# A fused recurrence and expert kernel: ScalarE normalises the next group's first rows ahead of the exponentials instead of behind them

## The edit

In the loop over pairs of ScalarE's first phase, for the first pair of a group (`i == 0`) the two normalisations of the next group's first two tiles move from behind `exps(g)`, `norm_sd` and `states_high` to ahead of `exps(g)`. For the second pair (`i == 1`) nothing moves. No instruction is added or removed, and the waits inside `normalise` (the statistics, the scatters of four groups before, in group 0 the stores of zeros) move with it.

```diff
@@ -1136,13 +1136,15 @@
                     gates(p + 1)
                     take_logits(p + 1)
                 if i == 0:
+                    if g < GROUPS - 1:
+                        normalise(g + 1, range(2))
                     exps(g)
                     if g in (0, 2, 6, 10):
                         norm_sd(norm_chunk(g + 2))
                 if has_next:
                     states_high(p + 1, 1 - i)
-                if g < GROUPS - 1:
-                    normalise(g + 1, range(2 * i, 2 * i + 2))
+                if i == 1 and g < GROUPS - 1:
+                    normalise(g + 1, range(2, 4))
                 if p > 0:
                     take_z(p - 1)
                 act_high(p)
```

## The computation

```python
xn = layernorm(x)                                    # 8192 tokens x 256

# branch 1: a gated recurrence over the 2048 tokens of each sequence, 8 states
combined = xn @ W_in + b_in                          # 256 + 8 columns
gate = sigmoid(combined @ W_g + b_g)
state[t] = gate[t] * state[t-1] + (1 - gate[t]) * combined[t, 256:]
s = concat([combined[:, :256], state]) @ W_out + b_out

# branch 2: mixture of 32 experts, 4 of them for each token, and a shared expert
scores = softmax(xn @ wg.T)                          # 32 columns
keep the best 4 of 8 groups of experts, then the best 4 experts; w = their scores / their sum
cap = 1280 tokens for each expert; a token beyond it is dropped
y = sum over chosen e: w[e] * ((silu(xn @ w1[e]) * (xn @ w3[e])) @ w2[e])
z = (silu(xn @ sw1) * (xn @ sw3)) @ sw2

out = x + s * silu(y + z)
```

## The kernel as it stood

| | |
|---|---|
| time, median of 3 runs | 1094.47 us (1092.63 to 1099.79) |
| the profiled execution: time, span | 1092.08 us, 1090.2 us |
| PE / DVE / ACT / POOL busy | 89% / 73% / 53% / 67% of the span |
| mean granted TensorE clock | 0.965 of full speed |
| chain that ended last, by engine | PE 65%, DVE 9%, POOL 8%, issue 7%, ACT 7%, DMA 2% |
| of it, `slot_rows` scatters on POOL (L679) | 7% |
| `slot_rows` scatters x256 on POOL | 1000 ns mean, 256.0 us busy |
| ACT, all `rows` normalisations (L1014), in 60 to 320 us | x52, 594 ns mean |
| last of the 18 stores of zeros to `slot_rows` (SyncE) | issued at 26.3 us; issue to landing 7.8 / 9.9 / 12.2 us (min / median / max) |
| ScalarE, first `rows` of group 1 (L1014) | start at 39.83 us |

### Its profile

One profiled execution on the slowest core, in us unless ns is written; L12 is line 12 of the kernel. 1 busy time (PEld: TensorE's weight loads), 2 busy tenths in 40 slices (PEclk: granted clock), 3 DMA queues, 4 the chain that ended last, 5 costly groups with the idle time before them and its releaser, 6 DMA issues.

```text
span 1090.2 us, 29588 instructions
## 1 busy us (share of the span) xinstructions
PE 968.0 (89%) x7998; PEld 940.4 (86%) x7998; DVE 794.0 (73%) x2551; ACT 583.1 (53%) x1114; POOL 733.5 (67%) x571
## 2 busy tenths in 40 slices
PE   6778988989888888999999999999999999999910
PEld 4777887878877888999999999999999999999910
DVE  5778888887787756667666776677767776777787
ACT  4768888787885433434444444444444444444442
POOL 1067777777777767767776766666776767767745
PEclk9889999999999999999999999999999999999955
DMA  9933344433444878777887797788788797888699
GB/s 285 304 134 129 139 145 144 145 140 139 145 144 161 268 188 158 161 150 155 164 171 148 145 197 155 148 171 184 155 153 187 148 191 161 180 179 150 114 284 361
DMA packets 169412, 190.20 MB, mean 174 GB/s; under 512 B 19545, under 2 KB 161154, under 8 KB 169346
## 3 DMA queue, kind: packets, MB, share of 16 engines
q1 hardware_dynamic: 115408, 117.91, 35.7%
q0 software_dynamic: 53312, 71.50, 35.6%
q10 hardware_dynamic: 626, 0.01, 0.0%
HBM read 87.21 MB, written 105.79 MB: 177 GB/s over the span
## 4 chain that ended last, share of the span: by engine, by line
PE 65%; DVE 9%; POOL 8%; issue 7%; ACT 7%; DMA 2%; DVEq 0%; POOLq 0%; ACTq 0%; SPq 0%
PE h L781 12%; PE h L783 12%; PE h L782 12%; POOL slot_rows L679 7%; PE yb L799 6%; PE yb L801 6%; PE yb L800 6%; PE xt L765 6%; DVE s_all L1645 2%; DVE s_all L1642 2%; DMA y_sum<-y_more,y_idx 1%; ACT rows L1014 1%; DVE act L1323 1%; POOL y_sum L650 1%; DVE raw L1332 1%
## 5 line engine op out<-in xcount | busy, mean ns | idle before, releaser
L650 POOL DMA_INDIRECT y_sum<-y_more,y_idx x220 | 351.5, 1598 | 188.8 <-issue 137.3
L781 PE MATMUL h<-xh,w_hl 128*128 (+1 forms) x1392 | 410.5, 295 | 3.1 <-DVE xl L1317 1.9
L783 PE MATMUL h<-xl,w_hl 128*128 (+1 forms) x1392 | 395.0, 284 | 0.0
L782 PE MATMUL h<-xh,w_hl 128*128 (+1 forms) x1392 | 394.0, 283 | 0.0
L679 POOL DMA_INDIRECT slot_rows<-rows,dest_idx x256 | 256.0, 1000 | 111.0 <-issue 69.8
L1087 ACT ACTIVATE acth<-act 128x512 fp32r<-128x512 f32 x174 | 109.7, 631 | 327.0 <-PE yb L801 308.5
L781 PEld LDWEIGHTS h<-xh,w_hl 128*128 128x128 f32 x1392 | 265.1, 190 | 5.1 <-issue 4.0
L782 PEld LDWEIGHTS h<-xh,w_hl 128*128 128x128 f32 x1392 | 265.4, 191 | 0.0
L783 PEld LDWEIGHTS h<-xl,w_hl 128*128 128x128 f32 x1392 | 265.2, 191 | 0.0
L1327 DVE TENSOR_TENSOR actl<-act,acth 128x512 fp32r<-128x512 f32 x174 | 120.5, 693 | 178.8 <-ACT acth L1087 178.6
L799 PE MATMUL yb<-w_hl,acth 128*128 128x256 f32 x696 | 197.5, 284 | 12.1 <-DVE y_more L1581 7.4
(11 more groups left out here) (215 smaller groups left out, 1391.5 us busy)
## 6 DMA issues: line engine op xcount, KB each, us to landing
rows<-slot_rows SPq DMA_DIRECT2D x143, 289.0 KB, 4.8
raw<-L_ffn_w SPq DMA_DIRECT2D x99, 256.0 KB
slot_rows<-rows SPq DMA_DIRECT2D x47, 289.0 KB, 9.9
x_all<-L_attn_x SPq DMA_DIRECT2D x16, 512.0 KB, 6.5
out<-s_all SPq DMA_DIRECT2D x32, 256.0 KB, 6.3
y_sum<-yw SPq DMA_DIRECT2D x31, 256.0 KB
slot_rows<-rows,dest_idx POOLq DMA_INDIRECT x256
y_sum<-y_more,y_idx POOLq DMA_INDIRECT x220
```

The source lines that it names most:

```text
L650: pool.indirect_dma_start(y_dram, bass.IndirectOffsetOnAxis(y_idx[:, buf, t:t + 1], 0), y_out[buf][:, t, :], None, bounds_check=token_boun ...
L781: mm(out, high, xh[:, k, cols], start=(k == 0), stop=False)
L782: mm(out, low, xh[:, k, cols], start=False, stop=False)
L783: ins = mm(out, high, xl[:, k, cols], start=False, stop=(k == KD - 1))
```

## On the chip

Change in run time: +0.66%.

The changed kernel takes 1100.23 us (median; 1098.4 to 1105.85) and the kernel before 1093.37 us in the same comparison. The ratio is 1.0066, with a 95% interval of 1.0046 to 1.0085: about 7 us slower. The profiled execution took 1099.81 us with a span of 1098.0 us, 7.8 us longer than the span before.

What follows compares the result with a forecast made beforehand. POOL's scatters (about 20.4 us a group, the other engines 18.9) bound the first phase after 98.0 us; early gains of perhaps 1 us against 0 to 2 us lost once in group 0 sum near zero: 1094.2 us, range 1090.0 to 1098.5.

Steps and rivals of the forecast that it cites:

- The exchange: Within a group: TensorE's 1.40 us wait before its transposes goes, but states start about 0.6 us later; gain 0 to 0.4 us.
- the 1 us in the early groups: Groups 0 to 3: the gains within each group, 0 to 0.4 us, perhaps make 1 us in all.
- the sum near zero: Whole kernel: small gains in the early groups against a one-time delay of 0 to 2 us in group 0; 1094.2 us.
- The 0 to 2 us: Group 0, once: moved rows wait for the last store of zeros, landing at about 34 to 38.5 us, delaying the exponentials.
- The price of the early groups: Early groups, at worst: 0.3 us for VectorE in each reaches the first scatters, along with group 0's delay.
- slow case: First scatters: group 0's delay and VectorE's 0.3 us in each early group both reach them, giving about 1098 us.

## Review

### Why the prediction was wrong

**The main cause.** The changed kernel is 0.66% (about 7 us) slower mainly because of what the new order does in group 0, once. With the new order everywhere but in group 0 the ratio was 0.9994 (0.9969 to 1.0020); with the new order in group 0 alone it was 1.0046 (1.0025 to 1.0067). In group 0 the moved normalisations wait for the last of the 18 stores of zeros. ScalarE stands until it has landed (38.89 us), and only then come the normalised rows, the table load and the exponentials, which start 4.07 us later than before. By the third group all engines are 7 to 8 us late, and they stay late to the end of the first phase.

Two paths carry this to the end. One is POOL. It needs about 20.4 us for the 16 scatters of a group, and the other engines hand over a group in about 18.9 us, so from the third group on POOL never catches up. In the kernel before, that group's scatters start at 98.00 us and the last scatter at 393.69 us; after the change they start at 106.11 and 400.83 us. With POOL alone held back in the kernel before, so that the third group's scatters started at 105.98 us, the kernel was 0.81% slower (0.50 to 1.12%): a late POOL is enough. The other path is the engines beside POOL. The exponentials of the last group start at 347.47 us instead of 337.81 us, 9.66 us later, and with POOL held back at 337.50 us. In that run TensorE waited 10.5 us for the first experts' rows; in the changed kernel it waited 2.9 us, as before the change. No kernel had the other engines late and POOL on time, so which of the two sets the end of the changed kernel isn't shown.

Nine kernels follow, each with the start of the third group's scatters and of the last group's exponentials in one profiled execution. But for the kernel with POOL held back, the ratio rises roughly with both columns, so the table doesn't part the two paths.

| kernel | third group's scatters, us | last exponentials, us | ratio to before |
|---|---|---|---|
| before | 98.00 | 337.81 | 1 |
| zeros from another buffer, old order | 97.43 | 336.75 | 0.9986 (0.9963 to 1.0009) |
| old order, the wait for the zeros added | 98.40 | 338.88 | 1.0016 (0.9999 to 1.0032) |
| new order in group 0 only, no wait for the zeros | 98.91 | 339.19 | 1.0023 (1.0004 to 1.0043) |
| new order in groups 1 to 14 only | 99.14 | 340.57 | 0.9994 (0.9969 to 1.0020) |
| the whole change, no wait for the zeros, two sets of runs | 101.55, 102.40 | 342.88, 343.80 | 1.0022 (1.0000 to 1.0043), 1.0043 (1.0018 to 1.0068) |
| new order in group 0 only | 104.87 | 344.12 | 1.0046 (1.0025 to 1.0067) |
| old order, POOL held back | 105.98 | 337.50 | 1.0081 (1.0050 to 1.0112) |
| the change | 106.11 | 347.47 | 1.0066 (1.0046 to 1.0085) |

**Point by point.**

1. *POOL's scatters bound the first phase from about 98 us on, and only their start can move the end.* The first half held. After the change the windows show the same saturation (31 scatters in 140 to 180 us, 30.86 us busy, as before the change in 100 to 140 us), and the delay at the start, 8.1 us, is 7.1 us at the last scatter and 7.8 us in the span. That a late start moves the end is shown by the kernel with POOL alone held back. That nothing else can isn't shown: ScalarE starts the exponentials of the last group 9.66 us late, and TensorE waited no longer for the scattered rows than before.

2. *Within a group the change takes away TensorE's wait for the normalised rows, but the states and the low parts come later and eat the gain, so a group gains 0 to 0.4 us, and groups 0 to 3 perhaps 1 us in all.* The exchange held; between the later groups the gain was at the bottom of that, and the 1 us in the early groups did not come (see 4). Waits of TensorE between 110 and 330 us, before:

```profile
PE xt L765 <- ACT rows L1014: 17.0, 11, 2.3
PE gb L859 <- issue: 5.3, 15, 0.8
PE ls L838 <- DVE state_hl L1345: 4.7, 10, 0.5
```

and after (columns: us in total, times, longest):

```profile
PE gb L859 <- issue: 18.2, 16, 1.5
PE ls L838 <- DVE state_hl L1347: 11.1, 22, 1.8
```

The 17.0 us at the transposes are gone, and 19.3 us are added at the two others (13 at the gate inputs, 6.4 at the states). From one start of the exponentials to the next it was 18.87 us before (182.56 to 201.43) and 18.92 us after (192.59 to 211.51). With the new order in groups 1 to 14 alone, the change in time was not clear of zero (0.9994, 0.9969 to 1.0020).

3. *Once, in group 0, the moved rows wait for the last store of zeros, landing at about 34 to 38.5 us, and hold up the exponentials by 0 to 2 us.* This is the step that failed, and with it the sum near zero: the wait was foreseen, its price was too small. The exponentials of group 0 start 4.07 us later (41.30 instead of 37.23 us), and so does the first scatter (4.06 us). The 0 to 2 us left out the chain behind the landing: the rows (1.09 us) and the table load (1.28 us) now stand between it and the exponentials, so 38.89 + 1.09 + 1.28 gives 41.3 us. The latest landing in the prediction's own bound, 38.5 us, would have given 40.9 us, 3.6 us late; its middle, 36.2 us, would have given 1.3 us. The last store also landed at the late end: issued at 25.8 us, it would have been there at 35.5 us by the median of 9.7 us from issue to landing and at 38.8 us by the longest, 13.0 us. In the four traces in which rows waited for it, they started between 38.89 and 40.40 us. That the wait was 5.97 us long is less telling: ScalarE reached it 3 us sooner than it had reached its exponentials before. Of these it already had 2.4 us at its rows of group 0 (23.52 instead of 25.90 us); the rest came while TensorE had the full clock (0.99) between 30 and 35 us, where it had half of it (0.50) before. The Trainium skill, in "ScalarE: Activation LUTs", What ACT_TABLE_LOAD costs, gives about 1283 ns for the load and about 1380 ns more for a drain at each switch; the load agrees (1.28 us), but here the exponentials start 0.02 us behind it and it starts 0.02 us behind the rows, so the measurement decides for 1.3 us.

4. *At worst the delay of group 0 and 0.3 us for VectorE in each early group reach the first scatters, about 1098 us; at best POOL's early waits, some 5 us, shrink.* The price of the early groups was too small too. The delay grows from 4.06 us at the first scatter to 6.18 us in the next group and 8.11 us in the one behind it, as POOL's waits for ScalarE between the first and the third of these starts grow from 5.2 to 9.6 us. The growth goes with the new order in the groups behind group 0. In the four traces that have it there, the third group's delay is larger than the first's by 4.1 us (the change), by 3.8 and 1.3 us (the whole change without the wait, two traces) and by 0.9 us (new order in groups 1 to 14 only). In the four with the old order there and POOL not held back, the difference lies between -0.8 and +0.5 us. What makes this growth stays open.

TensorE's clock moves at the same time. Windows (PE, PEld, DVE, ACT, POOL busy, then the granted clock), before:

```profile
35.00:40.00 5.00, 4.59 (x24) 4.39 (x24) 3.05 (x7) 4.86 (x10) 0.00 (x0) 0.64 1.10 290
...
60.00:65.00 5.00, 3.65 (x32) 3.46 (x32) 4.64 (x24) 4.50 (x10) 3.81 (x4) 1.00 0.33 121
...
95.00:100.00 5.00, 4.51 (x38) 4.21 (x36) 4.36 (x21) 4.07 (x9) 3.57 (x4) 1.00 0.47 172
```

and after:

```profile
35.00:40.00 5.00, 0.00 (x0) 0.00 (x0) 0.64 (x1) 1.09 (x2) 0.00 (x0) 0.69 1.09 283
...
60.00:65.00 5.00, 4.32 (x22) 4.18 (x23) 0.58 (x1) 1.87 (x6) 2.91 (x3) 0.66 0.35 122
...
95.00:100.00 5.00, 4.39 (x22) 4.13 (x21) 4.68 (x34) 3.96 (x8) 3.07 (x4) 0.50 0.42 143
```

TensorE does nothing from 35 to 40 us, as it waits for the transposes' rows, and then runs at half the clock (1.2 instead of 2.4 GHz) up to about 47 us. Two more stretches at half the clock, near 60 to 65 us and 94 to 101 us, have no counterpart before; each lies in one of the groups in which the delay grows by 2 us. Over 20 to 110 us the mean granted clock falls from 0.91 to 0.81. The Trainium skill, in "TensorE: Matmul & The Clock Gate", What's actually happening, says that an idle TensorE falls to the lower of its two clocks and gets the higher one back by activity; the trace agrees with that for the stretch behind 35 to 40 us. That these stretches make up the second 4 us isn't shown, and one trace speaks against it as the whole reason: with the new order in group 0 only, TensorE had half the clock from about 41 to 54 us and a mean of 0.83 over 20 to 110 us, and yet the delay was 7.14 us at the first scatter and 6.87 us at the third group's. No run held the clock fixed.

**How the 7 us divide.** Not by one part alone. The wait for the zeros added in the old order cost 0.16%, not clear of zero (-0.01 to 0.32%): the table load ran under it, the rows stood behind the exponentials, and ScalarE stood only until 37.94 us. The new order in group 0 without the wait cost 0.23% (0.04 to 0.43%), and the whole change without the wait 0.22% and 0.43% in two sets of runs. Both together in group 0 cost 0.46%. By the traces, then, the larger part of group 0's share is the wait together with what now stands behind it: the third group's scatters are 6.9 us late with both, 0.4 us with the wait alone and 0.9 us with the order alone. By the times alone this isn't clear, as these intervals overlap. The rest comes without the wait, from the early groups. How much of it belongs to which group stays open, as its size is that of the intervals: in the whole change without the wait the first scatter was 0.6 us late in one trace and 2.3 us in the other, with the exponentials at the same time in both.

The prediction's slow case, that the delay reaches the first scatters and gives about 1098 us, was the right direction with too small a size; the time came out 1.7 us above the range's end.

### What to carry to other kernels

Where an operation with a wait is moved ahead of another, add up the chain from the end of that wait through all that now stands behind it, and do so for the first iteration by itself: its wait is for other things than in the steady state. A queue that is saturated from some point on can turn a one-time delay ahead of that point into the time of the kernel, so look up where it was last waited for. Look at the engines beside it too: when they are as late as the queue, the traces don't tell which of them sets the end. For a series of transfers take the landing of the last one, at the late end of the spread, not the median.

### What was not expected of the hardware

A stop of some 5 us on TensorE didn't have one price. In the changed kernel 4.07 us at the exponentials were 4.06 us at the first scatter and 8.11 us 50 us later. With the new order in group 0 only, 5.57 us at the exponentials were 7.14 us at the first scatter and 6.87 us at the third group's. The mean granted clock over 20 to 110 us was 0.81 and 0.83 in these two, and 0.91 before the change. The stretches at half the clock also differ from one execution of the same kernel to the next. The whole change without its wait had the full clock from 24 to 40 us in one trace and half of it from about 28 to 38 and 44 to 55 us in the other.
